# The next expert's tokens are turned between the two layers of the present one

**Profiler page.** One profiled execution on the slowest core, in us unless ns is written; L12 is line 12 of the kernel. 1 busy time (PEld: TensorE's weight loads), 2 busy tenths in 40 slices (PEclk: granted clock), 3 DMA queues, 4 the chain that ended last, 5 costly groups with the idle time before them and its releaser, 6 DMA issues.

```text
span 607.6 us, 19724 instructions
## 1 busy us (share of the span) xinstructions
PE 504.8 (83%) x8006; PEld 350.6 (58%) x8006; DVE 447.2 (74%) x857; ACT 401.8 (66%) x1157; POOL 248.3 (41%) x258
## 2 busy tenths in 40 slices
PE   3979976889898878676699997798999989999872
PEld 2957765677677667565532223455666656666551
DVE  6699996121112159899898888989999999999970
ACT  1269992323422489676487779688888888887850
POOL 5327720000000068886440000545566666667533
PEclk9999996799999979877699999799999999999987
DMA  9511130024322111110055520000000000000000
GB/s 275 156 50 56 54 103 2 1 81 126 114 81 81 47 46 38 29 33 6 2 120 123 109 64 1 2 3 2 12 11 18 9 9 9 9 11 15 11 11 26
DMA packets 27422, 29.68 MB, mean 49 GB/s; under 512 B 4833, under 2 KB 19170, under 8 KB 27362
## 3 DMA queue, kind: packets, MB, share of 16 engines
q1 hardware_dynamic: 25314, 24.64, 15.3%
q0 software_dynamic: 2048, 4.20, 2.4%
HBM read 12.84 MB, written 9.70 MB: 37 GB/s over the span
## 4 chain that ended last, share of the span: by engine, by line
PE 47%; DVE 25%; issue 10%; POOL 8%; ACT 7%; DMA 1%; DVEq 0%; POOLq 0%; ACTq 0%
PE ps L879 12%; PE ps L952 7%; PE ps L856 7%; DVE MX L1494 5%; DVE BIG L1505 5%; PE ps L944 4%; POOL BIG L526 4%; PE ps L988 3%; ACT BIG L1234 3%; DVE BIG L1445 3%; PE ps L684 2%; DVE MX L1430 2%; DVE XN L1326 2%; PE ps L1006 2%; PE ps L764 2%
## 5 line engine op out<-in xcount | busy, mean ns | idle before, releaser
L1172 ACT ACTIVATE PRS<-ps,MX 128x32 f32<-128x32 f32 (+5 forms) x384 | 103.6, 431 | 17.0 <-DVE MX L1494 16.9
L1494 DVE TENSOR_REDUCE MX<-ps 128x4 f32<-128x512 f32 (+7 forms) x128 | 92.1, 739 | 15.3 <-PE ps L862 15.3
L856 PE MATMUL ps<-kz,qy 64*128 64x384 f32 (+7 forms) x512 | 86.0, 449 | 5.0 <-POOL qy L594 2.7
L526 POOL DMA_INDIRECT BIG<-y_rows,SLOT x32 | 31.0, 968 | 141.7 <-DMA y_rows<-GATES 132.9
L1234 ACT ACTIVATE BIG<-ps,b 128x336 f32<-128x336 f32 x64 | 33.2, 541 | 56.0 <-PE ps L944 54.3
L1557 DVE TENSOR_TENSOR GATES<-ps,b 112x384 f32<-112x384 f32 x16 | 8.9, 558 | 82.9 <-PE ps L952 82.9
L879 PE MATMUL ps<-BIG,Vbd 128*32 128x256 f32 (+7 forms) x1024 | 55.7, 295 | 16.8 <-DVE BIG L1505 16.8
L1505 DVE STREAM_TRANSPOSE BIG<-PRS 128x512 f32<-128x512 f32 (+2 forms) x96 | 61.3, 665 | 0.0
L1172 ACT ACTIVATE XNS<-ps,MX 128x256 f32<-128x256 f32 (+1 forms) x128 | 47.6, 518 | 15.7 <-DVE MX L1494 15.7
L856 PEld LDWEIGHTS ps<-kz,qy 64*128 64x128 f32 x512 | 41.6, 190 | 22.4 <-issue 14.8
L879 PE MATMUL ps<-BIG,cf 128*32 128x256 f32 (+7 forms) x1024 | 52.4, 290 | 0.0
(11 more groups left out here) (160 smaller groups left out, 1133.7 us busy)
## 6 DMA issues: line engine op xcount, KB each, us to landing
BIG<-BIG SPq DMA_DIRECT2D x48, 128.0 KB, 2.3
BIG<-in_L_ffn_W_dram SPq DMA_DIRECT2D x16, 256.0 KB, 3.5
xin_rows<-zeros SPq DMA_DIRECT2D x1, 2688.0 KB
BIG<-xin_rows SPq DMA_DIRECT2D x8, 336.0 KB, 4.8
y_rows<-GATES SPq DMA_DIRECT2D x8, 336.0 KB, 2.9
X<-in_L_attn_x_dram SPq DMA_DIRECT2D x4, 512.0 KB, 6.3
out_dram<-OB SPq DMA_DIRECT2D x16, 128.0 KB, 1.8
b<-in_L_ffn_b_dram SPq DMA_DIRECT2D x1, 512.0 KB, 4.9
```

What stands on the lines that cost most here:

```text
L526: pool.indirect_dma_start(G[:, t, :], None, y_rows, bass.IndirectOffsetOnAxis(SLOT[:, t:t + 1], 0)).then_inc(gathered[c], 16)
L856: pe.matmul(both, q, kz[r:r + 64, par, :, 0:kn], start=(at == 0), stop=False, skip_group_check=True, tile_position=(r, 0))
L1172: last = act.activation(PR1[slot][:, to:to + kn], PS[slot][:, i, src:src + kn], ACT.Exp, bias=MX1[:, slot, j, i, g:g + 1])
L1494: a = dve.tensor_reduce(MX1[:, slot, j, :, :], PS[slot][:, :, at:at + 2 * kn].rearrange("p i (g k) -> p i g k", g=2), AX.X, ALU.max, negat ...
```

**Old kernel.**

| | us |
|---|---|
| time, median of 3 executions (608.24 to 608.61) | 608.26 |
| the profiled execution: its time | 609.36 |
| the profiled execution: its span | 607.6 |
| TensorE busy in the span | 504.8 (83%) |
| VectorE busy | 447.2 (74%) |
| ScalarE busy | 401.8 (66%) |
| GpSimd busy | 248.3 (41%) |

**Computes.**

```python
eb = buf[:E * capacity].reshape(E, capacity, D)      # 8 experts, 641 places each (672 in the kernel), D = 128
h = jax.nn.gelu(jnp.einsum('ecd,edf->ecf', eb, W1) + b1[:, None, :], approximate=False)   # F = 512
y = jnp.einsum('ecf,efd->ecd', h, W2) + b2[:, None, :]
yf = y.reshape(E * capacity, D)
gathered = yf[jnp.minimum(slot, E * capacity - 1)]
out_flat = jnp.where(valid[:, None], gathered, 0.0) * combine_w[:, None]
```

**Patch.** The six transposes (turn_tokens) of expert e+1 are issued on TensorE after the last layer 1 matmul of expert e and ahead of its layer 2; the copies to EBT (keep_tokens) of expert e+1 come on VectorE ahead of the two bias additions of expert e. Expert 0's transposes are issued ahead of the last projection of the attention's first half, its copies at the beginning of VectorE's expert 0. SyncE loads the rows EB ahead of W1 and W2, except for expert 0.

```diff
             def expert(e, par, age, left):          # SyncE
                 after(sp, moe["down"], 2 * e - 2)
-                sp.dma_start(W1s[:, par, :], w1_dram[:, ds(e * FF, FF)]).then_inc(experts_in[par], 16)
-                sp.dma_start(W2s[:, par, :, :], w2_dram[:, ds(e * FC, FC), :]).then_inc(experts_in[par], 16)
                 if age == 0:
+                    sp.dma_start(W1s[:, par, :], w1_dram[:, ds(e * FF, FF)]).then_inc(experts_in[par], 16)
+                    sp.dma_start(W2s[:, par, :, :], w2_dram[:, ds(e * FC, FC), :]).then_inc(experts_in[par], 16)
                     sp.wait_ge(scattered, 16 * TILES)
                 sp.dma_start(EB[:, par, :, :], xin_view[:, ds(e, 1), :, :].rearrange("r a i d -> r (a i) d")
                              ).then_inc(rows_in[par], 16)
+                if age:
+                    sp.dma_start(W1s[:, par, :], w1_dram[:, ds(e * FF, FF)]).then_inc(experts_in[par], 16)
+                    sp.dma_start(W2s[:, par, :, :], w2_dram[:, ds(e * FC, FC), :]).then_inc(experts_in[par], 16)
                 if age:
                     store(e - 1, 1 - par)
...
                         turn_new(4)                 # TensorE, end of windowed()
+                    if not left and not begin:
+                        turn_tokens(0, 0)
                     if not left:
                         project(A, w_out0, n, par)
...
-            windowed(0, HALF)
-
-            def expert(e, par, age, left):
-
-                arrived = 16 * (e // 2 + 1) if isinstance(e, int) else even(e, par) + 16
-                pe.wait_ge(rows_in[par], arrived)
+            def arrived(e, par):
+
+                return 16 * (e // 2 + 1) if isinstance(e, int) else even(e, par) + 16
+
+            def turn_tokens(e, par):
+
+                pe.wait_ge(rows_in[par], arrived(e, par))
                 after(pe, moe["cols"], 2 * e)
                 for i in range(ET):
                     t = pe.transpose(PS[0][:, i // 3, ER * (i % 3):ER * (i % 3) + ER], EB[:, par, i, :],
                                      const["ident"][0:ER, 0:ER])
                     if i % 3 == 2:
                         t.then_inc(moe["turned"], 1)
-                pe.wait_ge(experts_in[par], 2 * arrived)
+
+            windowed(0, HALF)
+
+            def expert(e, par, age, left):
+
+                pe.wait_ge(experts_in[par], 2 * arrived(e, par))
                 for f in range(FC):
                     for h in (0, 1):
...
                                   EBT[:, par, C2 * h:C2 * h + C2], start=True, stop=True).then_inc(moe["up"], 1)
+                if left:
+                    turn_tokens(e + 1, 1 - par)
                 for h in (0, 1):
                     pe.wait_ge(moe["gelu"], 8 * e + 8)
...
-            def expert(e, par, age, left):          # VectorE
+            def keep_tokens(e, par):
                 for h in (0, 1):
                     dve.wait_ge(moe["turned"], 2 * e + h + 1)
                     after(dve, moe["up"], 8 * e - 8)
                     dve.tensor_copy(EBT[:, par, C2 * h:C2 * h + C2], PS[0][:, h, 0:C2]).then_inc(moe["cols"], 1)
+
+            def expert(e, par, age, left):
+                if age == 0 and par == 0:
+                    keep_tokens(e, par)
+                if left:
+                    keep_tokens(e + 1, 1 - par)
```

**Effect.** New time over old: 0.9943, so faster.

The changed kernel takes 604.46 us (median of 7 executions, 602.76 to 607.05) against 608.26 us (606.68 to 610.34): ratio 0.9943, 95% interval 0.9918 to 0.9968, a gain of about 3.8 us where 7.8 were forecast. Executions over 1.5% above the fastest of their kernel do not enter a ratio. The profiled execution spans 602.6 us (607.6 before).

A forecast was written before the change was run, and what follows sets the result against it. The prediction took the experts to run as one chain on TensorE, the gather behind it released by the last expert's store. Its terms, 7.3 + 1.4 - 0.9 = 7.8 us saved, gave 600.5 us, range 598.8 to 602.8.

The forecast's parts named there:

- The load gives back 0 to 0.5 us for each of six experts, 0.9 us in all: Experts 2 to 7, ahead of layer 2: rows landing after layer 1's end cost TensorE about 0.15 us each, 0.9 us.
- the landing: Load of the rows: estimated 3.4 to 3.9 us from issue, so 4.75 to 5.25 us after layer 2's end.
- layer 1's end: TensorE, experts: layer 1 was to end 4.8 us after the layer 2 before it, the moment the rows are needed.
- Each of experts 1 to 7 loses 1.05 us of transposes and waiting, 7.3 us: Between layer 2 and next layer 1: 1.1 us goes, less 0.05 us by which transposes overfill the 0.72 us hole; 7.3 us.
- Expert 0's transposes fit into a wait for VectorE ahead of the projection and save 1.4 us: Attention's last projection: TensorE idles 1.90 us ahead of it, which holds transposes that took 1.38 us after it; 1.4 us saved.
- Time saved among the experts reaches the end: Behind the experts: the last expert's store releases the gather of results, so time saved on TensorE should reach the end.

**Why the prediction came out wrong.**

The kernel became 3.8 us faster, and 7.8 were forecast. The direction and most of the mechanism were right; the step that failed is the price of the rows' load, and in it the time that the rows take to land.

**The main cause.** The change lets TensorE need the next expert's rows one layer earlier, right behind the present expert's layer 1 (its first stage of matmuls; layer 2 is the second), but SyncE still asks for them only when the expert before is through. Layer 1 lasts 4.7 us, and the rows come 5.9 us after its beginning: 1.5 us until the issue and 4.4 us until they land. TensorE waits 0.8 to 1.6 us in each of six experts, 7.8 us in all, and more than half of what the change takes away is given back. Shown: with the rows loaded one expert earlier the wait is gone and the time 597.4 us against 604.7, 7.3 us less; with the rows issued just ahead of the store it is 599.2 us, against 608.3 for the kernel before beside it.

**"The load gives back 0 to 0.5 us for each of six experts, 0.9 us in all": wrong.** It gives back 6.4 to 7.2 us: from expert 1's layer 1 to expert 7's the changed kernel takes 71.1 and 71.9 us in two traces, and 64.7 us in each of the two traces without the wait. The issue came when it was forecast, 1.32 us after layer 2's end on average (1.35 forecast). The mis-sized term is the landing: 3.4 to 3.9 us forecast, 4.4 measured. It was taken from the weights of layer 1 (W1), 256 KB, which had landed in 3.4 us in the same place of the queue, with up to 0.5 us added for the 336 KB of the rows; the difference there is 1.0 us. The runs show that the neighbours in the queue count: the rows land in 3.2 us with nothing ahead, in 3.7 us behind the store of an earlier expert's results with the weights held back, and in 4.4 us behind the store with the weights following. W1 lands in 2.7 us with only W2 behind it, so its 3.4 us held such a delay already, and the larger rows have more of it. How much of their 1.0 us comes from their size and how much from their layout is open. A smaller error is layer 1's end, which comes 4.5 us after layer 2's end and not 4.8. The hint was in the page before: in their old place, behind the store and both weights, the rows landed in 4.8 us.

```profile
BIG<-in_L_ffn_W_dram SPq DMA_DIRECT2D x16, 256.0 KB, 3.5
BIG<-xin_rows SPq DMA_DIRECT2D x8, 336.0 KB, 4.8
```

The Trainium skill, "DMA: Bandwidth & Descriptors", section "Two DMAs through the same engine are not ordered", says that within one queue of one DMA engine descriptors start in order but are pipelined. The runs fit that: a place ahead in the queue does not shield a transfer, 4.4 us with the weights behind it against 3.7 without. The Trainium skill, on the same page, section "Rules for kernel authors", advises to "Issue the DMA early, do compute, wait on its semaphore late"; here, with the rows issued one expert earlier, that was worth 7.3 us.

**"Each of experts 1 to 7 loses 1.05 us of transposes and waiting, 7.3 us": right in kind, too small.** Without the wait for the rows an expert takes 10.79 us against 12.18 before, 1.39 us less; seven would be 9.7 us. The sum was taken from layer 2's end to layer 1's beginning, 1.11 us; but in an unbroken stream the next layer 1 begins 0.17 us before the last matmul of layer 2 ends. And the transposes, which were to push layer 2 back by 0.05 us, start beneath the last matmuls of layer 1: layer 2 begins 5.46 us after layer 1's beginning on average, 5.55 before. This error went against the first one and hid 2.4 us of it, which was luck.

**"Expert 0's transposes fit into a wait for VectorE ahead of the projection and save 1.4 us": right.** This move alone gave 606.9 us against 608.8, 1.9 us, with an interval of 0.9 to 3.5 us.

**The sum.** 9.7 us for seven experts and 1.9 for expert 0, less 6.4 to 7.2 for the wait, make 4.4 to 5.2 us; measured were 3.8 and 4.1 us in two sets of executions, each uncertain by 1.2 to 1.5 us.

**"Time saved among the experts reaches the end": right on average, not in the one profile.** There GpSimd's first gather of the experts' results came 7.3 us earlier and the end 5.0, with the granted clock at 0.51 from 317 to 323.5 us. The same kernel in another execution had 1.00 there, and a span of 598.4 us With the wait removed the time fell by 7.3 us, as much as the six experts gained (6.4 to 7.2 us). The profile also flattered the change at the start: in the kernel before, the end of the attention's first half ran mostly at the lower level from 93 us on (granted clock 0.64 from 93 to 107 us), from ahead of all that the change touches (a projection there took 1.22 us, and 0.71 after). Two profiles alone would have given a wrong account; the six experts in between, at full clock in both, are what can be compared.

**What to carry to other kernels.**

When work is moved earlier, move the load that feeds it by the same amount, or work out its landing with all that is under way beside it: here two transfers issued 0.5 and 1.1 us later cost 0.7 us. The landing time of one transfer in a place of the queue is not the price of another, larger one put there: 3.4 us for W1, 4.4 for the rows. And when a saving shrinks, look for a wait that has changed its name: VectorE's copies and the transposes went out of the chain, and a transfer came in.

**What the hardware showed that was not expected.**

- Transfers issued behind another one delay it: the 336 KB of rows took 4.4 us with 512 KB issued 0.5 and 1.1 us later, and 3.7 us without them.
- In one execution, with the weights loaded ahead of the rows, five of six waits of 2.4 to 3.8 us cost TensorE more than their length: after one of 3.37 us layer 2 began at a granted clock of 0.50 and took 7.73 us instead of 5.41. After the shortest, 2.39 us, it took 5.41; with waits up to 1.7 us, in the two traces of the changed kernel, the clock stayed at 1.00.
- The same program differs by up to 7 us between executions (600.2 to 607.2 us), and the lower clock fell on different stretches in the two that were traced; one of them, at 0.51 for 6.5 us, came while TensorE's rows show it busy. The Trainium skill, "TensorE: Matmul & The Clock Gate", section "What's actually happening", says that the window in which the chip watches the engine is free-running and does not reset when a kernel starts; two traces with the lower clock on different stretches fit that.
